# Expert stage of a gated cross-attention layer: two words per row moved by another VectorE instruction, and a weight load issued by another engine

## The chip, the core and the metric

The kernel runs on one core of one Trainium2 chip. The metric is the device time of one execution in microseconds (us). The engines are TensorE (PE, with its weight loads as PEld), VectorE (DVE), ScalarE (ACT), GpSimd (POOL) and SyncE (SP), which here only issues DMAs.

## The reference

Two layers with residuals. The first is a masked cross attention, the second a mixture of eight experts of which each token takes two:

```python
x = x + tanh(g_xattn[0]) * xattn(layernorm(x), ctx, ctx, mask, ...)
x = x + tanh(g_ffn[0])   * ffn(layernorm(x), ...)

# ffn
bids = sigmoid(x @ conf_w.T + conf_b) * wealth          # E = 8
top_bids, selected = top_k(bids, 2)
combine = sum(one_hot(selected) * softmax(top_bids)[..., None])
ffn_e(x) = (silu(x @ gate_w[e].T) * (x @ up_w[e].T)) @ down_w[e].T
output = sum_e ffn_e(x) * combine[..., e]
```

There are 16 x 128 = 2048 tokens of width 256; an expert's inner width is 1024. All data is fp32.

## The kernel before

**Two stages.** The first stage does the attention and the routing, and writes each token's normalized row twice into a table in DRAM (`expert_rows`), sorted by expert. A row has 258 words: 256 values, the routing weight, and the token's number. The second stage, from about 177 us on, goes through the experts e = 0 to 7 and in each through blocks of 128 rows; the number of blocks is read from a register. In this data the eight experts have 1, 1, 2, 1, 15, 1, 1 and 17 blocks, 39 in all.

**One block on TensorE.** `x_transposed(n+1)` (L1064, into `ps_x`) turns the next block's rows in the middle of block n. `gate_up(c)` (L1074, `ps_g` and `ps_u`) does the gate and up products of one half of the inner width in three passes (high by high, low by high, high by low). `act_transposed` (L1080) turns the activations of the half before, and `down` (L1089, L1090, L1092, into `ps_y`) multiplies by the down weights. The order in a block is gate_up(0), act_transposed(1), down(0), gate_up(1), x_transposed(n+1), act_transposed(0), down(1). Both `down` calls of block n work on block n-1's activations, or half of them, so they have their operands early. The next block's gate_up(0) waits for `x_ok`, which VectorE gives after `x_lo`.

**The other engines in a block.** ScalarE does silu (L1151), the high parts `x_hi` (L1147) and `a_hi` (L1155) and half of y (L1160). VectorE does act = silu times up (L1227), then in `x_rest(n+1)` first the move of the row's two extra words into a ring (`meta`, L1220) and then `x_lo` (L1222), then `a_lo` (L1231) and y (L1238). GpSimd (`scatter`) takes the token numbers out of `meta` (L1291), copies y (L1292) and adds the rows to the output by an indirect DMA (L1275).

**Weights.** An expert's gate and up weights (2 MB) and down weights (1 MB) are loaded into `raw[slot]`, slot = e mod 2, and split into a high and a low part. In the first block of expert e: ScalarE rounds the high part of expert e+1's gate and up weights in four pieces (L112, `w_hi`), and VectorE forms the low part from two SBUF tensors (L116, `w_lo<-raw,w_hi`); ScalarE rounds expert e's own down weights in two pieces (L112, `w_dn`), and GpSimd forms their low part, again from two SBUF tensors (L116, `w_dn<-raw,w_dn`), counting `dn_split`.

**SyncE's queue.** For each block SP waits until `xb` has been transposed and its two words are moved (`xt_ps`, `meta_ok`), then loads the next block's rows (L1026, 129 KB). In an expert's first block it then writes padding rows for the next expert (L88), waits until VectorE has split expert e's gate and up weights (L1031), and loads expert e+2's gate and up weights into the slot that this frees (L93, 2 MB). The down weights of expert e+1 (L97, 1 MB) are issued by ScalarE in the first block of e, between rounding the first down piece and the second silu, after a wait that the slot's down weights (those of e-1) are all split: `dn_split >= 2e + 1`.

Of the kernel before, what the change touches and what calls it, by code (L numbers as in the profile page):

```python
# [13 lines left out]
B, S, DM, H = 16, 128, 256, 8  # L14
# [9 lines left out]
ROW = DM + 2  # L24
# [3 lines left out]
GU_PIECES, DN_PIECES = GU // PIECE, DN // PIECE  # L28
# [7 lines left out]
ALU, ACT = mybir.AluOpType, mybir.ActivationFunctionType  # L36
# [907 lines left out]
def phase_b(nc, b_ctx, g):  # L944
# [3 lines left out]
    load_gu, load_dn, gu_piece, dn_piece, round_piece, rest_of_piece = (g[n] for n in (  # L948
        "load_gu", "load_dn", "gu_piece", "dn_piece", "round_piece", "rest_of_piece"))
    gu_ld, dn_ld, gu_hi, gu_split, dn_hi, dn_split = (g[n] for n in (  # L950
        "gu_ld", "dn_ld", "gu_hi", "gu_split", "dn_hi", "dn_split"))
# [8 lines left out]
    meta, silu, a_hi, a_lo = (early[n] for n in ("meta", "silu", "a_hi", "a_lo"))  # L960
    xb = sb("xb", [P, ROW])
# [53 lines left out]
    def pairs_before(e, slot):  # L1015

        return (e - slot) // 2

    def count(eng, g):
        return eng.snap(g, min_val=E, max_val=2 * T // P + E)  # L1020

    def sync(sp):
        def load(n, row):
            sp.wait_ge(xt_ps, n + 1)
            sp.wait_ge(meta_ok, n + 1)
            sp.dma_start(xb[:, :], xs[bass.ds(row, P), :]).then_inc(xb_ld, 16)  # L1026

        def waits(*pairs):
            for s, n in pairs:
                sp.wait_ge(s, n)  # L1030
                sp.nop(nofuse=True)  # L1031

        def before(e):
            sp.wait_ge(pad_in, 16 * (e + 1))
            sp.nop(nofuse=True)

        def body(n, slot, e, j, has_next, in_first):
            load(n, sp.snap(e * REGION + j * P, min_val=0, max_val=E * REGION - P))
            with in_first():
                if has_next[0]:  # L1040
                    pad(sp, e + 1)
                if has_next[1]:
                    waits((gu_split, GU_PIECES * (e + 1)), (gu_ld[slot], 16 * (pairs_before(e, slot) + 1)))
                    load_gu(sp, e + 2, slot)

        g = over_blocks(sp, body, before)
        load(count(sp, g), 0)
        sp.wait_ge(xb_ld, 16 * (count(sp, g) + 1))
        sp.nop(nofuse=True)
# [92 lines left out]
    def scalar(act):  # L1142
        at, turn = ring(act, "meta_act", META, META - 1)

        def x_part(n):
            act.wait_ge(xt_ps, n + 2)
            act.activation(x_hi[:, :, :].rearrange("p k s -> p (k s)"), ps_x[:, 0:DM], ACT.Copy).then_inc(x_hi_ok, 1)  # L1147

        def gate(n, c):
            act.wait_ge(gu_ps, 2 * n + c + 1)  # L1150
            act.activation(silu[c][:, :], ps_g[c][:, :], ACT.Silu).then_inc(silu_ok, 1)  # L1151

        def a_part(c, at_count):
            act.wait_ge(at_ps, at_count)
            act.activation(a_hi[c][:, :, :].rearrange("p k s -> p (k s)"), ps_t[c][:, :], ACT.Copy).then_inc(a_hi_ok, 1)  # L1155

        def y(n):
            act.wait_ge(yb_ps, n + 1)
            w = meta[:, bass.ds(at(), 1), 0:1].rearrange("p a b -> p (a b)")
            act.activation(y_part[:, :], ps_y2[:, DM:2 * DM], ACT.Copy, scale=w).then_inc(part_ok, 1)  # L1160
            turn()

        act.wait_ge(init_ok, 1)
        act.activation(silu[0][:, :], act_s[1][:, :], ACT.Silu).then_inc(silu_ok, 1)
        act.wait_ge(ctrl_ok, 1)
        x_part(0)

        def round_gu(e, slot, pieces):
            act.wait_ge(gu_ld[slot], 16 * (pairs_before(e, slot) + 1))
            for i in pieces:  # L1170
                round_piece(act, gu_piece(slot, i), gu_hi)

        def round_dn(e, slot, pieces):
            act.wait_ge(dn_ld[slot], 16 * (pairs_before(e, slot) + 1))
            for i in pieces:
                round_piece(act, dn_piece(slot, i), dn_hi)

        def body(n, slot, e, j, has_next, in_first):
            if has_next[0]:
                with in_first():  # L1180
                    act.wait_ge(left_a, 1)
                    round_gu(e + 1, 1 - slot, range(GU_PIECES // 2))
            gate(n, 0)
            a_part(1, 2 * n + 1)
            with in_first():
                if has_next[0]:
                    round_gu(e + 1, 1 - slot, range(GU_PIECES // 2, GU_PIECES))
                round_dn(e, slot, range(DN_PIECES // 2))
                if has_next[0]:
                    act.wait_ge(dn_split, DN_PIECES * e + 1)  # L1190
                    load_dn(act, e + 1, 1 - slot)
            gate(n, 1)
            x_part(n + 1)
            a_part(0, 2 * n + 2)
            with in_first():
                round_dn(e, slot, range(DN_PIECES // 2, DN_PIECES))
            y(n)

        g = over_blocks(act, body)
        n = count(act, g)  # L1200
        a_part(1, 2 * n + 1)
        y(n)

    def vector(dve):
        at, turn = ring(dve, "meta_dve", META, META - 1)
        to, turn_to = ring(dve, "meta_to", META, 0)
        y_at, turn_y = ring(dve, "y_dve", YRING, YRING - 1)
        zero = sem("zero")
        dve.sem_inc(meta_ok, 1)
        dve.tensor_copy(meta[:, META - 1, 1:2], pad_id[:, :]).then_inc(zero, 1)  # L1210
        fill = [meta[:, :, 0], act_s[1][:, :], a_hi[0][:, :, :].bitcast(F32), a_lo[0][:, :, :].bitcast(F32)]
        for ap in fill:
            dve.memset(ap, 0.0).then_inc(zero, 1)
        dve.wait_ge(zero, len(fill) + 1)
        for s in (act_ok, a_ok, yb_ok, init_ok):
            dve.sem_inc(s, 1)

        def x_rest(n):
            dve.wait_ge(x_hi_ok, n + 1)
            dve.tensor_copy(meta[:, bass.ds(to(), 1), :].rearrange("p a b -> p (a b)"), xb[:, DM:ROW]).then_inc(meta_ok, 1)  # L1220
            turn_to()
            dve.tensor_tensor(x_lo[:, :, :].rearrange("p k s -> p (k s)"), ps_x[:, 0:DM],  # L1222
                              x_hi[:, :, :].rearrange("p k s -> p (k s)").bitcast(F32), ALU.subtract).then_inc(x_ok, 1)

        def times_up(n, c):
            dve.wait_ge(silu_ok, 2 * n + c + 2)
            dve.tensor_tensor(act_s[c][:, :], silu[c][:, :], ps_u[c][:, :], ALU.mult).then_inc(act_ok, 1)  # L1227

        def a_rest(c, a_count):
            dve.wait_ge(a_hi_ok, a_count)  # L1230
            dve.tensor_tensor(a_lo[c][:, :, :].rearrange("p k s -> p (k s)"), ps_t[c][:, :],  # L1231
                              a_hi[c][:, :, :].rearrange("p k s -> p (k s)").bitcast(F32), ALU.subtract).then_inc(a_ok, 1)

        def y(n):
            dve.wait_ge(part_ok, n + 1)
            dve.wait_ge(y_copied, n + 1)
            w = meta[:, bass.ds(at(), 1), 0:1].rearrange("p a b -> p (a b)")
            dve.scalar_tensor_tensor(y_ring[:, bass.ds(y_at(), 1), :].rearrange("p a b -> p (a b)"), ps_y2[:, 0:DM], w,  # L1238
                                     y_part[:, :], ALU.mult, ALU.add).then_inc(yb_ok, 1)
            turn()  # L1240
            turn_y()

        x_rest(0)

        def rest_of_gu(e, slot, pieces):
            for i in pieces:
                dve.wait_ge(gu_hi, GU_PIECES * e + i + 1)
                rest_of_piece(dve, gu_piece(slot, i), gu_split)

        def body(n, slot, e, j, has_next, in_first):  # L1250
            if has_next[0]:
                with in_first():
                    rest_of_gu(e + 1, 1 - slot, range(GU_PIECES // 2))
            times_up(n, 0)
            a_rest(1, 2 * n + 1)
            if has_next[0]:
                with in_first():
                    rest_of_gu(e + 1, 1 - slot, range(GU_PIECES // 2, GU_PIECES))
            times_up(n, 1)
            x_rest(n + 1)  # L1260
            a_rest(0, 2 * n + 2)
            y(n)

        g = over_blocks(dve, body)
        n = count(dve, g)
        a_rest(1, 2 * n + 1)
        y(n)

    def gpsimd(pool):
# [42 lines left out]
        pool.nop(nofuse=True)  # L1312

    return {"sync": sync, "tensor": tensor, "scalar": scalar, "vector": vector, "gpsimd": gpsimd}


# [42 lines left out]
```

## Time and profile before

| | us |
|---|---|
| three runs | 573.37, 577.25, 579.39 (median 577.25) |
| profiled execution, its own time | 573.88 |
| its span, first to last instruction | 572.1 |
| PE busy | 508.0 (89%) |
| DVE busy | 285.0 (50%) |
| ACT busy | 250.9 (44%) |
| POOL busy | 209.6 (37%) |

Busy times are sums over the whole span; the two stages have different limits. The expert stage takes about 395 us of it. A block in the middle of a long expert takes 9.53 us from one block's first matmul to the next one's.

### The profile page before, as it was taken

To read this page: it belongs to the slowest core of one execution; us is meant where nothing else is said; L and a number is where in the kernel's file an instruction comes from. 1 tells how busy PE (TensorE), PEld (TensorE's weight loads), DVE (VectorE), ACT (ScalarE), POOL (GpSimd) and SP (SyncE) were. 2 spreads that over 40 slices of the span, in tenths; PEclk is the share of its full clock that TensorE was granted. 3 is DMA by queue.
4 is the path that set the end of the run, shared out by engine and by line. 5 is a ranking of instruction groups with operands and counts; after the bars stand their busy time and mean duration, and the time that the engine had idled before them with its cause. 6 is when DMAs were issued, how large, how long until landed. Compare 5 with 4: busy or idle time off the path is not lost.

```text
span 572.1 us, 12012 instructions
## 1 busy us (share of the span) xinstructions
PE 508.0 (89%) x3223; PEld 417.3 (73%) x3224; DVE 285.0 (50%) x708; ACT 250.9 (44%) x660; POOL 209.6 (37%) x238
## 2 busy tenths in 40 slices
PE   4899998999823989899999999998999999999990
PEld 3677777777612878778888888887788888888870
DVE  1656777776662784943333333349333333333330
ACT  1467666765612874832323232357423232323220
POOL 6221545644262674742121212138722121212121
PEclk9999999999965999999999999999999999999996
DMA  8543222211125885821111112174111112111111
GB/s 276 200 150 120 67 76 75 76 56 39 39 102 191 290 292 193 292 58 28 28 28 28 28 28 28 28 208 150 28 28 28 28 28 28 28 28 28 28 20 18
DMA packets 27003, 49.86 MB, mean 87 GB/s; under 512 B 3296, under 2 KB 23904, under 8 KB 24928
## 3 DMA queue, kind: packets, MB, share of 16 engines
q1 hardware_dynamic: 17968, 32.18, 16.7%
q0 software_dynamic: 7296, 9.47, 9.6%
q10 hardware_dynamic: 1712, 7.88, 4.3%
q8 instruction: 13, 0.21, 0.1%
q14 instruction: 14, 0.11, 0.1%
HBM read 36.76 MB, written 12.75 MB: 87 GB/s over the span
## 4 chain that ended last, share of the span: by engine, by line
PE 76%; DVE 6%; issue 6%; ACT 5%; DMA 3%; POOL 2%; SPq 0%; DVEq 0%; POOLq 0%; ACTq 0%
PE ps_g L1074 19%; PE ps_u L1074 19%; PE ps_y L1090 11%; PE ps_t L1080 5%; PE ps_y L1089 5%; PE bank L555 3%; ACT pr L459 3%; DVE qk_t L701 2%; PE bank L578 2%; POOL expert_rows L408 2%; PE bank L545 2%; PE bank L538 2%; PE ps_s L571 1%; PE bank L607 1%; PE ps_x L1064 1%
## 5 line engine op out<-in xcount | busy, mean ns | idle before, releaser
L1227 DVE TENSOR_TENSOR act_s<-silu,ps_u 128x512 f32<-128x512 f32 x76 | 52.1, 686 | 176.8 <-ACT silu L1151 176.8
L1151 ACT ACTIVATE silu<-ps_g 128x512 f32<-128x512 f32 x76 | 45.4, 597 | 190.5 <-PE ps_u L1074 190.5
L1090 PE MATMUL ps_y<-w_dn,a_hi 128*128 (+1 forms) x312 | 117.8, 406 | 1.0 <-DVE y_ring L1238 1.0
L1291 POOL CAST ids<-meta 128x1 int32 x39 | 10.2, 261 | 201.0 <-DVE y_ring L1238 191.3
L1089 PE MATMUL ps_y<-w_dn,a_lo 128*128 (+1 forms) x273 | 79.6, 292 | 0.0
L1275 POOL DMA_INDIRECT out<-y_out,ids x40 | 64.2, 1604 | 30.7 <-POOL y_out L1292 30.4
L1074 PE MATMUL ps_g<-w_hi,x_hi 128*128 128x512 f32 x152 | 62.3, 410 | 8.1 <-DVE x_lo L1222 8.1
L1090 PEld LDWEIGHTS ps_y<-w_dn,a_hi 128*128 128x128 f32 x312 | 58.8, 189 | 9.8 <-DVE y_ring L1238 1.2
L1074 PE MATMUL ps_u<-w_hi,x_hi 128*128 128x512 f32 x152 | 60.7, 400 | 0.0
L1074 PE MATMUL ps_g<-w_hi,x_lo 128*128 128x512 f32 x152 | 60.7, 399 | 0.0
L1074 PE MATMUL ps_u<-w_lo,x_hi 128*128 128x512 f32 x152 | 60.5, 398 | 0.0
L1074 PE MATMUL ps_g<-w_lo,x_hi 128*128 128x512 f32 x152 | 60.5, 398 | 0.0
L1074 PE MATMUL ps_u<-w_hi,x_lo 128*128 128x512 f32 x152 | 60.2, 396 | 0.0
L1089 PEld LDWEIGHTS ps_y<-w_dn,a_lo 128*128 128x128 f32 x273 | 51.4, 188 | 1.8
L1231 DVE TENSOR_TENSOR a_lo<-ps_t,a_hi 128x512 fp32r<-128x512 f32 x77 | 52.4, 681 | 0.1
L116 POOL TENSOR_TENSOR w_dn<-raw,w_dn 128x1024 fp32r<-128x1024 f32 x16 | 42.8, 2683 | 23.1 <-ACT w_dn L112 23.1
L459 ACT ACTIVATE pr<-ps_s,ntop 128x128 f32<-128x128 f32 x128 | 45.0, 377 | 10.8 <-DVE ntop L706 10.8
L1155 ACT ACTIVATE a_hi<-ps_t 128x512 fp32r<-128x512 f32 x77 | 46.2, 601 | 0.0
L1080 PE MATMUL ps_t<-ident,act_s 128*128 128x128 f32 x308 | 46.1, 272 | 0.0
L1080 PEld LDWEIGHTS ps_t<-ident,act_s 128*128 128x128 f32 x308 | 37.2, 140 | 5.3
L1074 PEld LDWEIGHTS ps_g<-w_hi,x_hi 128*128 128x128 f32 x152 | 28.7, 189 | 16.3 <-DVE x_lo L1222 10.7
L116 DVE TENSOR_TENSOR w_lo<-raw,w_hi 128x1024 fp32r<-128x1024 f32 x28 | 34.3, 1265 | 7.2 <-ACT w_hi L112 7.1
(155 smaller groups left out, 910.7 us busy)
## 6 DMA issues: line engine op xcount, KB each, us to landing
raw<-in_w_experts SPq DMA_DIRECT2D x8, 2048.0 KB, 8.2
raw<-in_w_experts ACTq DMA_DIRECT2D x7, 1024.0 KB, 5.0
xb<-expert_rows SPq DMA_DIRECT2D x39, 129.0 KB, 2.0
x_all<-in_x SPq DMA_DIRECT2D x16, 128.0 KB, 3.4
out<-x SPq DMA_DIRECT2D x16, 128.0 KB, 1.7
ctx_s<-in_ctx_t SPq DMA_DIRECT2D x15, 128.0 KB, 2.3
expert_rows<-pad_rows SPq DMA_DIRECT2D x8, 129.0 KB, 2.6
mask_s<-in_mask SPq DMA_DIRECT2D x8, 128.0 KB, 2.6
```

Of the source, the lines that this page charges most:

```text
L116: eng.tensor_tensor(lo, src, hi.bitcast(F32), ALU.subtract).then_inc(done, 1)
L459: ins = act.activation(pr[:, b % 2, h, :], ps_s[:, j, m * S:(m + 1) * S], ACT.Exp, bias=ntop[:, b % 2, h:h + 1], accum_out=rsum[:, b % 2, ...
L555: ins = pe.matmul(ps_qk[:, m, :], wq_s[:, kk, m * P:(m + 1) * P], xn_t[:, b % 2, kk, :], start=(kk == 0), stop=(kk == KD - 1))
L1074: ins = pe.matmul(bank[:, :], x_part[:, kk, :], w_part[:, at:at + CH], start=(i == 0), stop=(i == len(passes) - 1))
L1080: ins = pe.transpose(ps_t[c][:, n * P:(n + 1) * P], act_s[c][:, n * P:(n + 1) * P], ident[:, :])
L1089: pe.matmul(ps_y2[:, 0:DM], a_lo[c][:, n, :], w[:, 0:DM], start=False, stop=False)
L1090: ins = pe.matmul(ps_y2[:, :], a_hi[c][:, n, :], w, start=(k == 0), stop=(k == KI - 1))
L1151: act.activation(silu[c][:, :], ps_g[c][:, :], ACT.Silu).then_inc(silu_ok, 1)
L1155: act.activation(a_hi[c][:, :, :].rearrange("p k s -> p (k s)"), ps_t[c][:, :], ACT.Copy).then_inc(a_hi_ok, 1)
L1227: dve.tensor_tensor(act_s[c][:, :], silu[c][:, :], ps_u[c][:, :], ALU.mult).then_inc(act_ok, 1)
L1231: dve.tensor_tensor(a_lo[c][:, :, :].rearrange("p k s -> p (k s)"), ps_t[c][:, :], a_hi[c][:, :, :].rearrange("p k s -> p (k s)").bitcast( ...
L1275: pool.indirect_dma_start(out[:, :], bass.IndirectOffsetOnAxis(ap=ids[:, 0:1].bitcast(U32), axis=0), y_out[:, :], None, compute_op=ALU.add ...
```

## The change

The two words of a row are moved by a tensor-tensor maximum of the words with themselves, in place of a copy. The load of the next expert's down weights leaves ScalarE's program and stands in SyncE's, in an expert's first block behind the load of the gate and up weights, with the same wait on `dn_split`. SyncE comes to it for each of e = 0 to 6.

```diff
@@ sync, body @@
                 if has_next[1]:
                     waits((gu_split, GU_PIECES * (e + 1)), (gu_ld[slot], 16 * (pairs_before(e, slot) + 1)))
                     load_gu(sp, e + 2, slot)
+                if has_next[0]:
+                    waits((dn_split, DN_PIECES * e + 1))
+                    load_dn(sp, e + 1, 1 - slot)
@@ scalar, body @@
                 round_dn(e, slot, range(DN_PIECES // 2))
-                if has_next[0]:
-                    act.wait_ge(dn_split, DN_PIECES * e + 1)
-                    load_dn(act, e + 1, 1 - slot)
@@ vector, x_rest @@
             dve.wait_ge(x_hi_ok, n + 1)
-            dve.tensor_copy(meta[:, bass.ds(to(), 1), :].rearrange("p a b -> p (a b)"), xb[:, DM:ROW]).then_inc(meta_ok, 1)
+            dve.tensor_tensor(meta[:, bass.ds(to(), 1), :].rearrange("p a b -> p (a b)"), xb[:, DM:ROW], xb[:, DM:ROW],
+                              ALU.max).then_inc(meta_ok, 1)
```

## Rows read from the trace of the kernel before

**Rows 1.** The page's first line: span and instructions.

```profile
span 572.1 us, 12012 instructions
```

**Rows 2.** Windows table (start:end, length, busy of each engine, clock, DMA share, GB/s).

```profile
255.00:369.00 114.00, 114.00 (x599) 95.15 (x598) 41.10 (x85) 34.67 (x72) 25.24 (x36) 1.00 0.17 28
...
237.00:238.00 1.00, 1.00 (x6) 0.77 (x6) 1.00 (x1) 0.84 (x1) 1.00 (x2) 1.00 1.04 442
```

**Rows 3.** Table of waits, 165 to 425 us: total us, times, longest.

```profile
PE ps_g L1074 <- DVE x_lo L1222: 8.1, 8, 1.8
```

**Rows 4.** PE timeline: block starts that waited (start, length, [idle before <- releaser]).

```profile
180.97 0.79 PE L1074 MATMUL ps_g<-w_hi,x_hi 128*128 128x512 f32 x1 [1.31 <-DVE x_lo L1222]
...
203.97 0.50 PE L1074 MATMUL ps_g<-w_hi,x_hi 128*128 128x512 f32 x1 [0.96 <-DVE x_lo L1222]
...
214.73 0.50 PE L1074 MATMUL ps_g<-w_hi,x_hi 128*128 128x512 f32 x1 [0.98 <-DVE x_lo L1222]
...
246.08 0.50 PE L1074 MATMUL ps_g<-w_hi,x_hi 128*128 128x512 f32 x1 [0.51 <-DVE x_lo L1222]
```

**Rows 5.** DVE timeline: the two-word copy, twice held and once not.

```profile
202.23 1.36 DVE L1220 COPY meta<-xb 128x2 f32 x1
...
233.66 1.74 DVE L1220 COPY meta<-xb 128x2 f32 x1
...
283.71 0.16 DVE L1220 COPY meta<-xb 128x2 f32 x1
```

**Rows 6.** POOL timeline: the first down split of expert 1.

```profile
200.36 3.20 POOL L116 TENSOR_TENSOR w_dn<-raw,w_dn 128x1024 fp32r<-128x1024 f32 x1
```

**Rows 7.** POOL timeline: both down splits of experts 3 and 5 together.

```profile
231.94 5.79 POOL L116 TENSOR_TENSOR w_dn<-raw,w_dn 128x1024 fp32r<-128x1024 f32 x2 [1.97 <-ACT w_dn L112]
...
387.27 5.67 POOL L116 TENSOR_TENSOR w_dn<-raw,w_dn 128x1024 fp32r<-128x1024 f32 x2 [2.07 <-ACT w_dn L112]
```

**Rows 8.** Instructions of the tile raw: ns min/median/max; then two from DVE's timeline.

```profile
L116 DVE TENSOR_TENSOR w_lo<-raw,w_hi x28: 1205/1216/1831, 182.3 to 397.4; 128x1024 fp32r<-128x1024 f32 x28
...
236.99 1.83 DVE L116 TENSOR_TENSOR w_lo<-raw,w_hi 128x1024 fp32r<-128x1024 f32 x1 [0.27 <-ACT w_hi L112]
...
392.27 1.76 DVE L116 TENSOR_TENSOR w_lo<-raw,w_hi 128x1024 fp32r<-128x1024 f32 x1 [0.34 <-ACT w_hi L112]
```

**Rows 9.** DVE timeline: one instruction with a PSUM input, one small tensor-tensor.

```profile
167.05 0.16 DVE L839 TENSOR_TENSOR rows<-wrec,ratio 128x2 f32<-128x2 f32 x1
...
235.65 0.67 DVE L1231 TENSOR_TENSOR a_lo<-ps_t,a_hi 128x512 fp32r<-128x512 f32 x1
```

**Rows 10.** SP timeline: row loads of three blocks that follow an expert's first block.

```profile
193.28 0.34 SPq L1026 DMA_DIRECT2D xb<-expert_rows  x1
...
203.91 0.33 SPq L1026 DMA_DIRECT2D xb<-expert_rows  x1
...
235.72 0.33 SPq L1026 DMA_DIRECT2D xb<-expert_rows  x1
```

**Rows 11.** DMA issues of those three loads (size, us from issue to landing), same order.

```profile
xb<-expert_rows SPq DMA_DIRECT2D x1, 129.0 KB, 5.8
...
xb<-expert_rows SPq DMA_DIRECT2D x1, 129.0 KB, 6.4
...
xb<-expert_rows SPq DMA_DIRECT2D x1, 129.0 KB, 5.5
```

**Rows 12.** PE timeline: the transposes that use those three loads.

```profile
200.80 0.38 PE L1064 MATMUL ps_x<-ident,xb 128*128 128x128 f32 x2
...
211.53 0.38 PE L1064 MATMUL ps_x<-ident,xb 128*128 128x128 f32 x2
...
243.35 0.38 PE L1064 MATMUL ps_x<-ident,xb 128*128 128x128 f32 x2
```

**Rows 13.** The page's DMA issues: weight loads, KB each, median us to landing.

```profile
raw<-in_w_experts SPq DMA_DIRECT2D x8, 2048.0 KB, 8.2
raw<-in_w_experts ACTq DMA_DIRECT2D x7, 1024.0 KB, 5.0
```

## The prediction

> **What bounds the kernel now.** The page's first line gives the span that the sum must come back to, 572.1 us [rows 1]; the profiled execution's own time is 573.88 us, 1.8 us more. The change touches only the expert stage, so the next view is the table of windows there. In the middle of a long expert TensorE is busy for 114.00 of 114.00 us at a granted clock of 1.00 [rows 2]: no instruction of another engine sets the time there, and nothing that makes VectorE, ScalarE or SyncE shorter can bring anything in such blocks. What can be won lies where TensorE waits. The table of waits for 165 to 425 us names one wait that belongs to this change: the first gate matmul of a block waits for `x_lo` 8 times, 8.1 us in all [rows 3]. On PE's timeline the first of these, 1.31 us, is the start of the stage, where everything is waited for; the other seven, 6.8 us together, stand at the end of the first block of each of the experts 0 to 6, with 0.96, 0.98 and 0.51 us among them [rows 4].
>
> VectorE's timeline shows what makes `x_lo` late. The two-word copy ahead of it takes 0.16 us in a quiet block, but 1.36 and 1.74 us in two of the seven first blocks [rows 5]. On POOL's timeline, at the same moments, the first down split is running: it starts at 200.36 and ends at 203.56 [rows 6], and the copy that began at 202.23 ends at 203.59. There are seven such pairs, one for each of the experts 0 to 6, and each copy ends so, 0.03 to 0.04 us after the split. So the copy doesn't work for 1.4 us, it stands until GpSimd's instruction is over. Most of TensorE's 6.8 us comes from this; it is the whole prize of the change's first part.
>
> **Part one, the copy becomes a maximum.** Without a hold the new instruction costs what the old one did: a tensor-tensor on 128x2 took 0.16 us on this core [rows 9], the copy 0.16 [rows 5]. So 32 of the 39 blocks change by nothing, and were it a few tens of ns longer, VectorE's slack in those blocks hides it: PE never waits there [rows 2].
>
> What matters is whether the new form is held as well. The trace has a tensor-tensor on VectorE with both inputs in SBUF, in the same blocks: the low part of the gate and up weights, `w_lo<-raw,w_hi`. Its median is 1.216 us, its maximum 1.831 [rows 8]. The long one begins at 236.99; GpSimd's down splits of that time run until 231.94 + 5.79 = 237.73 [rows 7], and 237.73 + 1.09 = 238.82 is where it ends. A second begins at 392.27 and ends at 394.03; GpSimd's splits end at 387.27 + 5.67 = 392.94, again 1.09 us before. Both began to stream when GpSimd was done. So an SBUF-and-SBUF tensor-tensor of VectorE is held by exactly this GpSimd instruction, as the copy is. An instruction of VectorE that takes one input from PSUM is not: `a_lo`, from 235.65, took 0.67 us [rows 9] with the second split running beside it. The maximum reads `xb` twice, both times from SBUF, so it is like `w_lo`, not like `a_lo`.
>
> Its cost is thus bounded by 0 (held as long as the copy) and by minus 6.8 us (never held). I take 0, because the row of the like operands shows the hold.
>
> **Part two, the down weights from SyncE.** What ScalarE saves is one DMA issue and one wait in seven blocks. Behind them on ScalarE stands the second silu, which in these blocks waits for TensorE's up product; that cover makes the saving nothing. Without it the saving would be seven issues of 0.34 us at most, taking SP's issue of a DMA as the measure [rows 10], 2.4 us.
>
> What SyncE takes on is more. It comes to the new wait in an expert's first block, right behind the 2 MB load, and behind it stand the next block's 129 KB of rows (L1026). Two things happen to those rows. First, the wait: it holds SP until GpSimd has made the previous expert's second down split. Where the previous expert has one block, that is late: for expert 4 it is 237.73 [rows 7], while the rows were issued at 235.72 [rows 10]; so they are issued about 3 us later, with two DMA issues to make. Second, the queue: the rows now stand behind 3 MB and not 2. Three places have little slack, the first blocks of experts 1, 2 and 4. Before, the rows land at 193.28 + 5.8 = 199.1, 203.91 + 6.4 = 210.3 and 235.72 + 5.5 = 241.2 [rows 10, 11]; the transposes that need them begin at 200.80, 211.53 and 243.35 [rows 12]. The slack is 1.7, 1.2 and 2.1 us. (In the others the 2 MB are long through, or there are none.)
>
> What the megabyte ahead adds: at least 1.05 MB at the best rate of a window here, 442 GB/s [rows 2], 2.4 us; by the medians, a 2 MB load lands in 8.2 us and a 1 MB load in 5.0 [rows 13], so another megabyte in line is 3.2; at most its own 5.0, as if it only began when the rest was done. The transfers already used the same engines in those windows, which speaks for the lower values: I take 2.8, between the first two. The rows are then late by 1.1, 1.6 and 0.7 us. But a late transpose moves PE, ScalarE and VectorE together, and GpSimd's first split, which holds the copy, isn't moved: lateness and hold overlap, and only the longer counts. PE waits 0.96, 0.98 and 0.51 us at the ends of those blocks already [rows 4]. What is left over is 0.1 + 0.6 + 0.2 = 0.9 us. With 2.4 it is 0.0 + 0.2 + 0.0 = 0.2; with 5.0 it is 2.3 + 2.8 + 2.4 = 7.5.
>
> The Trainium skill's page "DMA: Bandwidth & Descriptors", under "Issuing engines are not separate DMA queues", says that DMAs started by different engines run on the same 16 engines and interleave, and that the issuer only matters for its own issue time. By that the second part costs nothing. The trace agrees for the megabytes, but the order of the rows behind a load on one issuer shows in their 5.5 to 6.4 us [rows 11].
>
> The sum: 573.88 + 0 + 0 + 0.9 = 574.8 us for the profiled execution. Its time is at the low end of what is shown; the mean of its time and the three runs (573.37, 577.25, 579.39) is 575.97, the median of the three 577.25. For a run of which I don't know where in that spread it falls I add to the mean: 576.9.
>
> **The rivals.**
>
> *The hold is gone.* The maximum isn't held, TensorE's waits of 6.8 us go, and the late rows are no longer covered. For it speaks that the change replaces just the instruction that stands; against it the two held `w_lo` [rows 8]. Gain 6.8, given back 1.1 + 1.6 + 0.7 = 3.4: 573.88 - 3.4 = 570.5 on the profiled basis, 572.6 on the mean; with no lateness at all 567.1 and 569.2. It would be over 1% (5.8 us) only if the rows are hardly late. The Trainium skill's page "VectorE: DVE Perf Modes", under "Why tensor_tensor can't do 2×_2P or 4×", says that a copy can use both SBUF ports for one tensor and a tensor-tensor cannot; by that alone one would expect this case, but the held `w_lo` shows that leaving that mode isn't enough.
>
> *The rows are late.* Slower: the place is the transposes in the first blocks of experts 1, 2 and 4, the price 7.5 us when the megabyte costs its own 5.0 us. With a megabyte that costs p, what is left over is (p - 1.7 - 0.96) + (p - 1.2 - 0.98) + (p - 2.1 - 0.51) = 3p - 7.45 where all three are over their cover: it begins at p = 2.2, in expert 2's place, and reaches 1% (5.8 us) at p = 4.4. For it speaks that SP's new wait postpones the issue; against it that the engines have room. Profiled basis 581.4, mean 583.5.
>
> *Nothing moves.* The rows come in time behind the hold, and the change is 0.0 to 0.2 us: 573.9 and 576.0. It lies within the forecast's own range.
>
> **How the numbers follow.** Held and nearly covered (forecast, with the third rival in it): 0.74, its own range 573.5 to 580, the spread of the runs shown. Hold gone: 0.14. Rows late by much: 0.12. Range 8 in 10: 570 to 582; it takes in the middle of the first rival and most of the way to the second. About 1% is what a measurement here can tell from no change. Faster by over 1%: 0.08, about half of the first rival and a little spread. Slower by over 1%: 0.11, most of the second. Within 1%: 0.81.
>
> **What would show it.** Right: the seven maxima of first blocks still last 0.8 to 1.8 us and end 0.03 us after a down split of GpSimd; PE's waits for `x_lo` stay near 6.8 us or shrink only by what moves into waits for `xb`; the rows of experts 1, 2 and 4 land 2 to 3 us later. Wrong on part one: no maximum over 0.2 us in a first block. Wrong on part two: PE's transposes wait for the `xb` DMA by over 2 us, or the rows land no later than before.

## The result, and the profile after

The changed kernel takes 579.6 us (median of 14 runs, 576.5 to 586.8), the kernel before, run beside it, 573.8 us (14 runs, 572.7 to 579.4): a ratio of 1.0091, interval 1.0067 to 1.0116. By the ratio that is 5.2 us slower; 576.9 us had been forecast, which was meant as next to no change. The ratio is taken from the fast runs alone, without that of 586.8 us, so it is not the ratio of the two medians. The profiled execution took 582.1 us.

The page of the changed kernel, first line and weight loads [rows 1, 13]:

```profile
span 579.4 us, 12017 instructions
...
raw<-in_w_experts SPq DMA_DIRECT2D x8, 2048.0 KB, 8.4
raw<-in_w_experts SPq DMA_DIRECT2D x8, 1024.0 KB, 8.3
```

The megabyte now lands 8.3 us after its issue, not 5.0: it mostly stands behind the 2 MB. Next the instructions of the tile `meta` (ns min/median/max), then one pair from DVE's and POOL's timelines [rows 5, 7]:

```profile
L1220 DVE TENSOR_TENSOR meta<-xb x39: 146/154/1737, 179.9 to 560.4; 128x2 f32 x39
```

```profile
214.83 1.48 DVE L1220 TENSOR_TENSOR meta<-xb 128x2 f32 x1
...
233.93 6.16 DVE L116 TENSOR_TENSOR w_lo<-raw,w_hi 128x1024 fp32r<-128x1024 f32 x1
...
240.61 0.15 DVE L1220 TENSOR_TENSOR meta<-xb 128x2 f32 x1
```

```profile
212.96 3.32 POOL L116 TENSOR_TENSOR w_dn<-raw,w_dn 128x1024 fp32r<-128x1024 f32 x1 [2.10 <-ACT w_dn L112]
...
229.38 1.21 POOL L1292 CAST ids<-meta 128x1 int32 x1 [7.94 <-DMA out<-y_out,ids]
...
233.90 5.09 POOL L116 TENSOR_TENSOR w_dn<-raw,w_dn 128x1024 fp32r<-128x1024 f32 x2
```

The maximum is held as the copy was: 214.83 + 1.48 = 216.31, and GpSimd's first split ends at 212.96 + 3.32 = 216.28. Its longest is 1.74 us, as before. Five of the seven moves in first blocks are held; at experts 1 and 3 the move comes after the splits and takes 0.16 and 0.15 us. That the first part won nothing is shown by e1 below.

The second part cost time. SP's timeline in the first block of expert 1, the sizes and landings of the last two, and SP's own waits (total, times, longest) [rows 10, 11]:

```profile
190.17 0.34 SPq L93 DMA_DIRECT2D raw<-in_w_experts  x1
194.97 0.33 SPq L97 DMA_DIRECT2D raw<-in_w_experts  x1
197.23 0.34 SPq L1026 DMA_DIRECT2D xb<-expert_rows  x1
```

```profile
raw<-in_w_experts SPq DMA_DIRECT2D x1, 1024.0 KB, 7.6
xb<-expert_rows SPq DMA_DIRECT2D x1, 129.0 KB, 5.7
```

```profile
SPq L1031 <- POOL w_dn L116: 22.8, 3, 12.0
```

The rows of the next block leave at 197.23 and not at 193.28 [rows 10]. The last line is the new wait: SP stands for GpSimd's second split, which ends at 194.76 here. From its end it is 0.2 us to the issue of the megabyte and another 2.26 us to the rows, because SP goes through the end of one expert's loop and the start of the next. Before, the same way from the 2 MB load to the rows took 2.27 us.

TensorE's timeline and waits [rows 3, 4, 12], and the windows around the longer stall:

```profile
202.96 0.44 PE L1067 MATMUL ps_x<-ident,xb 128*128 128x128 f32 x2 [2.84 <-DMA xb<-expert_rows]
...
205.83 0.49 PE L1077 MATMUL ps_g<-w_hi,x_hi 128*128 128x512 f32 x1 [0.60 <-issue]
...
241.15 0.79 PE L1077 MATMUL ps_g<-w_hi,x_hi 128*128 128x512 f32 x1 [5.16 <-DVE x_lo L1223]
```

```profile
PE ps_x L1067 <- DMA xb<-expert_rows: 14.4, 2, 11.6
...
PE ps_g L1077 <- DVE x_lo L1223: 10.1, 7, 5.2
```

```profile
236.00:238.00 2.00, 0.00 (x0) 0.00 (x0) 2.00 (x1) 0.84 (x3) 2.00 (x2) 1.00 0.01 2
238.00:240.00 2.00, 0.00 (x0) 0.00 (x0) 2.00 (x1) 1.80 (x2) 0.99 (x1) 0.71 0.00 0
240.00:242.00 2.00, 0.85 (x2) 0.76 (x3) 2.00 (x6) 0.00 (x0) 0.00 (x0) 0.50 0.62 123
242.00:244.00 2.00, 2.00 (x6) 1.52 (x6) 2.00 (x3) 0.00 (x0) 1.68 (x2) 0.50 0.70 287
244.00:246.00 2.00, 2.00 (x7) 1.56 (x6) 0.34 (x1) 0.00 (x0) 1.23 (x2) 0.58 1.08 459
```

Two things cost time in this execution. At 202.96 PE has waited 2.84 us for late rows (11.6 us of the 14.4 is the start of the stage, as before). At 241.15 it has waited 5.16 us for `x_lo`: VectorE's second `w_lo` piece, running from 233.93, stood through both of GpSimd's splits (233.90 + 5.09 = 238.99, and 1.09 more to stream is 240.08). It had begun 0.03 us after the first split. In the kernel before the same piece began 0.02 us ahead of that split (231.94, [rows 7]) and ran unheld:

```profile
231.92 1.22 DVE L116 TENSOR_TENSOR w_lo<-raw,w_hi 128x1024 fp32r<-128x1024 f32 x1
```

While TensorE still waits, from about 238.8, its granted clock is 0.50, the lower level of 1.2 GHz, and stays so until about 245.7. From one `x_hi` to the next the two blocks grew from 10.18 to 12.97 us and from 11.54 to 16.97 us, 8.2 us together; the span grew by 7.3. Counted by causes, PE's waits for rows grew by 3.0 us (11.4 before), those for `x_lo` by 2.0 [rows 3], the stop at 205.83 is 0.6, and the 4.5 us of work at 0.50 behind the stall cost an estimated 2.3 us, half of them: 7.9 us.

### The profile page after: what moved, and what is told of

It is laid out like the page before. It is cut to its first block, busy times and chain, and to the rows that moved or that the text cites. A ratio compares the mean times of both kernels' runs of the same rounds, so it can differ in the third digit from the quotient of the medians.

```text
span 579.4 us, 12017 instructions
## 1 busy us (share of the span) xinstructions
PE 509.9 (88%) x3223; PEld 417.7 (72%) x3224; DVE 287.2 (50%) x708; ACT 251.4 (43%) x660; POOL 210.5 (36%) x238
## 3 DMA queue, kind: packets, MB, share of 16 engines
q1 hardware_dynamic: 18976, 39.52, 19.9%
## 4 chain that ended last, share of the span: by engine, by line
PE 73%; issue 6%; DVE 6%; ACT 5%; POOL 4%; DMA 3%; SPq 1%; DVEq 1%; POOLq 0%; ACTq 0%
PE ps_g L1077 18%; PE ps_u L1077 18%; PE ps_y L1093 11%; PE ps_t L1083 5%; PE ps_y L1092 5%; PE bank L555 3%; ACT pr L459 3%; DVE qk_t L701 2%; PE bank L578 2%; POOL expert_rows L408 2%; PE bank L545 2%; PE bank L538 2%; PE ps_s L571 1%; PE ps_x L1067 1%; PE bank L607 1%
## 5 line engine op out<-in xcount | busy, mean ns | idle before, releaser
L1292 POOL CAST ids<-meta 128x1 int32 x39 | 11.6, 297 | 206.4 <-DVE y_ring L1239 187.7
L1276 POOL DMA_INDIRECT out<-y_out,ids x40 | 62.9, 1572 | 30.7 <-POOL y_out L1293 30.4
L116 DVE TENSOR_TENSOR w_lo<-raw,w_hi 128x1024 fp32r<-128x1024 f32 x28 | 38.8, 1428 | 7.3 <-ACT w_hi L112 7.0
```

Of the source, the lines that this page charges most:

```text
L116: eng.tensor_tensor(lo, src, hi.bitcast(F32), ALU.subtract).then_inc(done, 1)
L1276: pool.indirect_dma_start(out[:, :], bass.IndirectOffsetOnAxis(ap=ids[:, 0:1].bitcast(U32), axis=0), y_out[:, :], None, compute_op=ALU.add ...
```

## The experiments

Two theories run through the expectations. L: SyncE issues the next rows late, and that is the loss. R: the late rows, and besides them a race between VectorE's pieces with two SBUF inputs and GpSimd's splits, which VectorE now loses for two splits in a row. In the first expectations Q is SyncE's load as the cause and M the maximum. All ratios are to the kernel before, run beside each.

| run | us | ratio, interval |
|---|---|---|
| e1 maximum alone | 574.6 | 1.0006 [0.9979, 1.0033] |
| e2 SyncE's load alone | 582.4 | 1.0132 [1.0092, 1.0171] |
| e3 SyncE's wait alone | 576.3 | 1.0035 [1.0008, 1.0062] |
| e4 before, move behind x_lo | 573.6 | 0.9987 [0.9959, 1.0015] |
| e5 SyncE loads early | 584.2 | 1.0162 [1.0133, 1.0190] |
| e7 early, move behind x_lo | 577.4 | 1.0058 [1.0029, 1.0088] |
| e8 changed, move behind x_lo | 578.9 | 1.0089 [1.0072, 1.0106] |
| e9 changed, second split later | 580.4 | 1.0132 [1.0094, 1.0170] |
| e10 before, both splits later | 579.2 | 1.0093 [1.0078, 1.0107] |
| e11 early, second split later | 578.1 | 1.0077 [1.0049, 1.0106] |
| e12 before, second split later | 574.2 | 1.0007 [0.9988, 1.0026] |
| e13 half by each | 579.6 | 1.0109 [1.0070, 1.0148] |
| e14 before, move on ScalarE | 573.1 | 0.9975 [0.9954, 0.9996] |
| e15 changed, move on ScalarE | 581.4 | 1.0113 [1.0071, 1.0155] |
| e16 changed, PE kept busy | 578.3 | 1.0068 [1.0036, 1.0100] |
| e17 e14, second split later | 576.4 | 1.0037 [1.0015, 1.0058] |

**Which part (e1, e2, e3).** e1 is the kernel before with the last hunk of the change; e2 has the first two hunks and keeps the copy; e3 keeps the load on ScalarE and gives SyncE only the wait:

```diff
@@ e3: sync, body @@
                     load_gu(sp, e + 2, slot)
+                if has_next[0]:
+                    waits((dn_split, DN_PIECES * e + 1))
```

> The kernel before with the maximum alone; ScalarE still issues the down weights. Theory Q (the loss is SyncE's load: rows of the next block late, and through the fuller DMA queue GpSimd late): ratio 1.000, within 0.3%; the seven maxima of first blocks still last 0.8 to 1.8 us, PE waits for x_lo about 6.8 us beside the 1.3 at the start. Rival M (the maximum costs it, by another hold on VectorE or GpSimd): ratio 1.007 to 1.012, and VectorE's low-part pieces held for several us. If the hold were gone: 0.988.

> The kernel before with SyncE's load of the down weights alone; the copy stays. Theory Q: ratio 1.007 to 1.012, PE waits 2 to 3 us for the rows in expert 1's first block. Rival M: 1.000.

> The kernel before with SyncE waiting in an expert's first block for the previous expert's down splits, as in the changed kernel, but ScalarE issues the load as before. If the late issue of the rows is what costs (Q by the wait): expert 1's rows are issued some 3 us later and land near their use at about 200.8 us, ratio 1.002 to 1.006. If it is the megabyte ahead of them in SyncE's queue (Q by the queue): they still land in time, ratio 1.000.

The maximum alone is neutral, and PE's waits for `x_lo` are as before (8.1 us, 8 times); the load alone has the whole loss. The wait alone has about 2 us of it, less than the load. The landings of the rows in e3 say why; in order the rows of the first blocks of experts 1, 2 and 4, issued at 196.71, 207.96 and 239.80:

```profile
xb<-expert_rows SPq DMA_DIRECT2D x1, 129.0 KB, 5.5
...
xb<-expert_rows SPq DMA_DIRECT2D x1, 129.0 KB, 2.7
...
xb<-expert_rows SPq DMA_DIRECT2D x1, 129.0 KB, 2.8
```

Counted from the 2 MB load ahead of them, the three leave 6.6, 7.1 and 5.0 us behind it, where it was 2.2 to 2.3 before. In the last two the 2 MB are nearly through by then, so the rows land fast. In the first, ScalarE issued its megabyte at 196.54, 0.17 us ahead of the rows, and they took 5.5 us, as behind SyncE's own megabyte (5.7). So here it is not the issuer's queue that counts but whether a megabyte was issued just ahead. The Trainium skill's page "DMA: Bandwidth & Descriptors", under "Issuing engines are not separate DMA queues", says that DMAs of all issuers share the 16 engines and that the issuer only matters for its own time of issuing; this row agrees. In e2 and the changed kernel SP's program puts the megabyte ahead of the rows each time; in e3 it came ahead of them at expert 1 alone.

The price of this, from the issue of the 2 MB to the landing of the rows, over the 8.07, 8.58 and 7.66 us before:

| | expert 1 | expert 2 | expert 4 |
|---|---|---|---|
| e3, wait alone | 4.0 | 1.2 | 0.1 |
| e2, wait and load | 4.3 | 3.9 | 3.9 |
| changed kernel | 4.7 | 4.1 | 2.7 |
| e13, wait and half the load | 3.8 | 2.8 | 1.5 |

At experts 2 and 4 the wait alone is thus worth 1.2 and 0.1 us, and SyncE's megabyte behind it 2.7 and 3.8 us more (e2 over e3). At expert 1 the two are not parted. In the changed kernel's profiled execution the wait at expert 4 was met at once, as the 2 MB were late themselves: the rows left 1.77 us behind them, sooner than before, and took 8.6 us to land.

e2's profiled execution (577.4 us, the shortest of its six) shows the late rows without a fall of the clock, which stands at 1.00 from 186 to 430 us:

```profile
PE ps_x L1067 <- DMA xb<-expert_rows: 15.7, 4, 11.4
PE ps_g L1077 <- DVE x_lo L1222: 6.4, 6, 1.7
```

Waits for rows grew by 4.3 us, those for `x_lo` shrank by 1.7, and 0.6 us is a stop like that at 205.83 above: 3.2 us, where the span grew by 3.4 to 575.5.

**The changed kernel again (e6).** One more profiled execution:

> The changed kernel, a second look. Theory L: PE waits 2 to 3 us for the rows of the block behind expert 1's first, as in the first look. If the 5 us hold of VectorE's low-part piece in expert 3's block is part of the rule, it is there again; if it comes from an order that turns from run to run, the look is 3 to 5 us shorter without it.

583.3 us, with other stalls: PE waited 1.91, 2.62 and 1.62 us for rows in the blocks of experts 1, 2 and 4, the clock was at 0.50 from 220 to 222 us, right behind the second, and `x_lo` of expert 3's block came only 1.74 us late. Late rows are in both executions; the hold through two splits is not (the longest `w_lo` pair here, at expert 1, takes 4.54 us).

**The move away from the hold (e4, e8, e14, e15).** In e4 (kernel before) and e8 (changed kernel, with its maximum) the move stands behind `x_lo`; in e14 (before) and e15 (changed) ScalarE makes it:

```diff
@@ e4, e8: vector, x_rest (e14, e15: without the added lines) @@
             dve.wait_ge(x_hi_ok, n + 1)
-            dve.tensor_copy(meta[...], xb[:, DM:ROW]).then_inc(meta_ok, 1)
-            turn_to()
             dve.tensor_tensor(x_lo[...], ps_x[:, 0:DM], x_hi[...], ALU.subtract).then_inc(x_ok, 1)
+            dve.tensor_copy(meta[...], xb[:, DM:ROW]).then_inc(meta_ok, 1)
+            turn_to()
@@ e14, e15: scalar, x_part @@
             act.activation(x_hi[...], ps_x[:, 0:DM], ACT.Copy).then_inc(x_hi_ok, 1)
+            act.activation(meta[...], xb[:, DM:ROW], ACT.Copy).then_inc(meta_ok, 1)
```

> The kernel before with the two-word copy behind x_lo in VectorE's program and not ahead of it. If PE's seven waits come from the hold of the copy: they go, 6.8 us less, ratio 0.988 to 0.990, the copies still last 0.8 to 1.8 us. If PE waits for something else that only shows at the same time (GpSimd's down split itself, y): ratio 1.000.

> The changed kernel with the maximum behind x_lo. Theory L (late rows set the blocks behind experts 1 and 4): 1.003 to 1.008 against before, PE still waits 2 to 3 us for rows. Rival (the loss is the held maximum, made worse by lateness): 1.000 or less.

> The kernel before with the move of the two words done by ScalarE right behind x_hi, a fourth way to do it, and none by VectorE. R: x_lo follows x_hi at once, the waits of [rows 5] (6.8 us) go; GpSimd's splits come no later than before, so PE waits for them at most 0.4 us in five to eight blocks as when the move stood behind x_lo: 568 to 573 us, ratio 0.990 to 0.999. If the held VectorE piece only moves on to w_lo, the time is as with the move behind x_lo, ratio 0.996 to 1.002.

> The changed kernel with the move on ScalarE. If the late rows carry the whole loss, this stands 0.8 to 1.2% above e14, with PE's waits for rows of 1.5 to 3 us at experts 1, 2 and 4 and none for x_lo over 1 us. If the hold of VectorE's move or the race for the port carries it, the two come within 0.3% of one another.

PE's waits in e14, then the one for rows in e15:

```profile
PE ps_x L1064 <- DMA xb<-expert_rows: 12.0, 1, 12.0
...
PE ps_g L1074 <- DVE x_lo L1222: 3.5, 2, 2.5
PE ps_y L1090 <- POOL w_dn L116: 1.9, 5, 0.4
```

```profile
PE ps_x L1067 <- DMA xb<-expert_rows: 19.9, 6, 11.5
```

By the difference of the ratios SyncE's load costs 1.02% with the move behind `x_lo` (e8, e4) and 1.38% with the move on ScalarE (e15, e14), against 0.85% with the maximum in its place (the change, e1). With no move held on VectorE the loss is not smaller (e15 was expected 0.8 to 1.2% above e14), and in e15 PE waits 19.9 - 11.5 = 8.4 us for rows: the late rows carry most of it; two waits for `x_lo`, of 1.6 and 1.8 us, are left there. The other half of the reading: of the 6.8 us of waits that left with the held move only 1.4 us (0.25% in e14) came back as time. PE now waits for GpSimd's split instead (1.9 us in five blocks), and one `x_lo` is 2.5 us late because a `w_lo` piece from 394.03 stood through a split from 393.85 to 396.81 and ended 1.09 us later. Behind that stall the granted clock was 0.50 from 400 to 402 us and 0.65 in the mean from 402 to 404, some 3.4 us at the lower level, an estimated 1.7 us lost. 6.8 - 1.9 - 2.5 - 1.7 is 0.7 us, by which e14's profiled span is shorter (571.4). e14 is 0.25% faster than the kernel before, with an interval that ends at 0.04%.

**Rows in time (e5, e7, e11), and splits later (e9, e10, e12, e17).** In e5 SyncE loads expert e's own down weights in e's first block, behind the rows and ahead of the 2 MB, where the wait has long been met; ScalarE's load and the first stage's load for expert 0 are dropped there. e7 is e5 with the move behind `x_lo`. In the second hunk e10 has the wait ahead of both pieces, and e17, which is e14 else, waits for `x_ok` at n + 2.

```diff
@@ e5, e7, e11: sync, body @@
                 if has_next[0]:
                     pad(sp, e + 1)
+                waits((dn_split, DN_PIECES * e + 1))
+                load_dn(sp, e, slot)
                 if has_next[1]:
@@ e9, e11, e12: gpsimd, body @@
                 for i in range(DN_PIECES):
                     pool.wait_ge(dn_hi, DN_PIECES * e + i + 1)
+                    if i:
+                        pool.wait_ge(meta_ok, n + 3)
```

> SyncE loads all down weights, but each expert's own ones in its own first block, behind that block's rows and ahead of the gate and up weights, where the wait for the slot (expert e-2's splits) is long over; the first stage's load of expert 0's moves with it. ScalarE issues none. Theory L (the loss is that SyncE waits for GpSimd's split ahead of the next rows): rows land no later than before, PE doesn't wait for them, ratio 0.997 to 1.002. Rival Q (a megabyte more in SyncE's queue costs by itself): PE waits 1 us or more for rows in experts 1, 2 or 4, ratio over 1.005.

> The early load by SyncE with the two-word copy behind x_lo as well. Theory L and the hold off PE's path: ratio 0.990 to 0.998. If what the copy held comes back at GpSimd's down split or VectorE's low parts, as in the run with the copy moved alone: 0.997 to 1.001.

e5 does away with late rows (0.59 us of wait is left) and is the slowest of all. DVE's and POOL's timelines of e5:

```profile
239.22 4.51 DVE L1218 COPY meta<-xb 128x2 f32 x1
```

```profile
238.46 5.23 POOL L116 TENSOR_TENSOR w_dn<-raw,w_dn 128x1024 fp32r<-128x1024 f32 x2
```

The copy ends at 243.73, the second split at 243.69. In the kernel before, the split pair ran from 231.94 to 237.73, and the copy ended at 235.40, between the two [rows 5, 7]. PE waited 3.7 to 4.5 us for `x_lo` three times in e5. In e7 the holds go on to what comes next: a `w_lo` piece of 6.15 us from 398.13, and an `x_lo` that was 4.9 us late. So L falls as a full account of what a SyncE load can do, and e9 to e12 part the two splits.

> The changed kernel, in which GpSimd's second split of the down weights also waits until VectorE has moved the two words of the next block; so two splits can't follow each other while VectorE's pieces and the move wait for the port. Theory R (two losses: the late rows, and VectorE held through two splits in a row): no piece of w_lo and no move of over 3 us is left (4.5 to 7.3 us in the changed kernel and its relatives), PE's waits for x_lo of over 3 us go, the waits for the rows of experts 1, 2 and 4 stay at 2 to 3 us each, 574 to 578 us, a ratio of 1.001 to 1.007 to the kernel before. If the late rows are the whole loss, the ratio stays at 1.008 to 1.010; if the held VectorE is the whole loss, it falls below 1.000.

> The kernel in which SyncE loads each expert's own down weights early (rows in time, but VectorE held through two splits, 1.0162), with the second split after the move. R: the waits of 3.7 to 4.5 us for x_lo go with the holds of 4.5 us, and the ratio falls from 1.016 to at most 1.003. If it is the fuller DMA that costs the time, or the weights' later arrival, the ratio stays above 1.010 though the holds are gone.

> The kernel before, in which only the second split waits for the move. The move is then held at most by the first split: R expects most of the holds of 0.8 to 1.7 us gone, and the second split 0.2 to 1.8 us later without a wait of PE for it, 570 to 575 us, ratio 0.992 to 1.001. If the wait by itself costs GpSimd its cover, PE waits for w_dn and the ratio is above 1.003.

> The kernel before, in which both of GpSimd's down splits wait until VectorE has moved the two words. R: the move is no longer held (median and maximum both near 0.16 us instead of 1.74), the PE waits for x_lo of [rows 5] (6.8 us in all) go, and PE waits for GpSimd's splits instead, which end 2 to 3 us later, by 0.3 to 1.5 us in six to eight blocks: 569 to 575 us, ratio 0.990 to 1.002. If the hold is hidden by what comes next in any case, the ratio stays at 1.000 with both waits gone; if the splits come too late for the down projection, PE waits over 2 us for them in a block each, ratio over 1.003.

> The kernel before with the move on ScalarE (as e14), and GpSimd's second split of the down weights behind x_lo of the next block. If holds through two splits eat the gain of e14: no w_lo piece over 3 us, the 13.8 us block falls to about 10.5, PE waits for splits 0.4 to 0.9 us in five to eight blocks, 568 to 572 us, ratio 0.990 to 0.997. If the wait puts the second split on PE's path (as both splits did, 1.25 us in eight blocks), the ratio is 1.000 to 1.006.

In e11 the copies of over 3 us are gone and half of the loss with them, 1.0162 to 1.0077: there the hold was real, though most of what it cost may be the lower clock behind the stalls (see e16). It stays 0.8% slower, more than R allowed; which part of the earlier load does that is open. In the changed kernel the same edit (e9) brings nothing back: 1.0132, against R's 1.001 to 1.007. Its rows still come late (waits of 1.40 and 1.55 us in the profiled execution), and no wait for `x_lo` there is over 1.8 us, though one `w_lo` piece of 3.40 us is left. So in the changed kernel it is the late rows, and the two-split hold adds no loss that the runs can tell. In the kernel before the edit is neutral (e12); against R's expectation the holds stay (longest copy 1.75 us, PE's waits for `x_lo` 8.3 us), as the first split alone makes them. Both splits later (e10) loses 0.9%: the copy is never held, and PE waits for GpSimd instead:

```profile
PE ps_y L1090 <- POOL w_dn L116: 9.9, 8, 1.3
```

e17's edit does not part the splits: with the move gone, `x_lo` comes so early that the wait is met at once; `w_lo` pairs of 5.0 us remain, and it is 0.4% slower, against 0.990 to 0.997 expected.

**What makes the rows late, and the clock (e13, e16).** In e13 SyncE loads the second half behind its wait, and ScalarE the first half where it loaded the whole before.

```diff
@@ e13: sync, body @@
-                    load_dn(sp, e + 1, 1 - slot)
+                    load_dn(sp, e + 1, 1 - slot, (1,))
@@ e16: tensor, body, before x_transposed(n + 1) @@
+            with in_first():
+                for _ in range(8):
+                    pe.transpose(ps_x[:, 0:P], ident[:, :], ident[:, :])
```

> The changed kernel with SyncE loading only the second half megabyte of the next expert's down weights, behind the same wait, and ScalarE the first half where the kernel before issued the whole. If the wait sets the rows' time, they are issued as late as in the changed kernel (197.2 us at expert 1, 193.3 before) and land at most 1 us sooner: PE's waits for rows stay at 1.5 to 3 us, ratio 1.006 to 1.012. If the megabyte ahead of them sets it, they land 2 us or more sooner, the waits fall under 1 us, ratio 1.000 to 1.005.

> The changed kernel with eight more transposes of the identity on PE ahead of the rows' in each expert's first block (about 8 x 0.22 = 1.8 us a block, in eight blocks; nothing reads what they write). If the half clock after the wait is a large part of the loss: waits for rows shrink from 2 to 3 us to about 1 us, no slice near them stands at 0.50, and late blocks get no longer (13 us), while blocks whose rows are in time get 1.8 us longer; in all 578 to 586 us with runs closer together than 576 to 587. If the clock has no part in it, late blocks stay as long as well, but slices at 0.50 appear as before.

With half the megabyte the rows of expert 1 leave as late as in the changed kernel (7.1 us behind the 2 MB load in both) and land 0.9 us sooner; the time is no better. ScalarE's half left at 197.50, 0.73 us ahead of the rows, so a whole megabyte was ahead of them there too. The wait sets when the rows leave; at experts 2 and 4, by the table above, the size ahead of them sets the rest.

e16 is undecided. The eight transposes took 0.9 us a block, not 1.8. PE's wait for rows shrank to 0.58 us, no slice stood at 0.50 there, and seven microseconds more of PE work cost nothing; but its interval overlaps that of the changed kernel, and an `x_lo` that was 3.67 us late (a move held through two splits, 4.51 us) was still followed by a clock of 0.50.

The mean granted clock of every run bounds what the clock can have cost. Twice what the mean lacks to 1, times the span, is the time at 0.50, and half of that time is the most that was lost by it; this is an estimate. The mean time at 0.50, the start of the stage included, is 35.9 us in the 102 runs of the kernel before beside the experiments, 38.3 in the 14 of the changed kernel, 39.6 in e2, 48.5 in e5, 37.8 in e11, 36.3 in e16 and 42.7 in e17. So the clock accounts for at most 1.2 us of the change's 5.2 and 1.9 of e2's 7.6. But it can be up to 6.3 of the 9.3 us of e5, 5.4 of the 6.1 that e11 wins back, and all that e17 lost.

## Why the prediction was wrong, point by point

**Held: the maximum, priced at 0.** The row of `w_lo` showed that a VectorE instruction with two SBUF inputs waits for GpSimd's split, and e1 measured 1.0006 with the same holds. The Trainium skill's page "SBUF — State Buffer", under "Who interferes with whom", says the same of two SBUF inputs against a GpSimd instruction that reads SBUF, and that the issue order decides who blocks. The trace agrees for one split: the `w_lo` piece that began 0.02 us ahead of it took 1.22 us, the one 0.03 us behind it was held. The holds through two splits do not follow from that: in e5 the copy had been waiting for 1.67 us when the second split began at 240.89, and was kept off all the same.

**Failed: the term p, the price of the megabyte and the wait, 2.8 us.** It measured 4.7, 4.1 and 2.7 us in the changed kernel and 4.3, 3.9 and 3.9 in e2; 3.9 in the mean, inside the bounds of 2.4 to 5.0 but not at the value taken. The forecast's own formula gives 3 x 3.9 - 7.45 = 4.3 us with it, 0.7%, in place of 0.9 us. The step went wrong twice. It let the wait ride along: "about 3 us later, with two DMA issues to make" was written down and then not added, and the wait alone is worth 1.2 and 0.1 us at experts 2 and 4 (e3), with 4.0 at expert 1, where ScalarE's megabyte came just ahead. And it took the megabyte too low: 2.7 and 3.8 us at experts 2 and 4, where 2.8 was taken for all three. "The transfers already used the same engines in those windows, which speaks for the lower values" was the wrong reason to choose by: the rows stand behind the same wait as the megabyte, so it goes ahead of them each time. The sign that the prediction named for being wrong on this part, a wait of over 2 us for rows, is there with 2.84 us.

**Partly held: lateness and hold overlap.** At expert 1 the rows were 2.84 us late and PE's stop ahead of the next gate product shrank from 0.96 to 0.60 us; so the cover was worth 0.4 us of the 0.96 assumed. The 4.3 us of the formula are thus not shown place by place: in this execution PE waited for rows at expert 1 alone.

**Left out.** A late block moves the next one's use: in the changed kernel expert 2's rows land 3.3 us later than before but PE, itself 2.1 us later, begins on them at 213.60, just as they land. On the other side stands the race for the same split: at expert 3 VectorE and GpSimd both came 2.0 us later than before, and their order turned by 0.05 us, which made the 5.16 us wait. And the clock: behind stalls of 1.8 us and more it was often at 0.50 for some 3 to 7 us, worth at most 1.2 us a run in the mean. These make the step from 4.3 to the measured 5.2 us and the runs' spread up to 586.8 plausible; beyond that bound they were not told apart.

**The basis.** The forecast stood on a mean of 576.0 us; its median over the 14 runs beside the changed kernel is 573.8. So 576.9 lies 2.7 us from the result only by luck: an error of +2.1 us in the basis offsets one of 4.9 us in the effect (5.8 between the medians, 0.9 forecast). The rival "rows are late" named the right place, queue and sign; it had 0.12 and deserved most of the chance. "The hold is gone" fell with e1, "nothing moves" with the ratio.

**The prize.** The 6.8 us of waits for `x_lo` were called the whole prize of the first part. e14 takes them away and gains 1.4 us: what stands behind them is GpSimd's split, the `w_lo` pieces and the clock behind one late piece.

## What to carry to other kernels

When a load with a wait is moved to a queue that also feeds the next block, price the wait first: how much later does the small transfer behind it leave, and what will then have been issued just ahead of it. Compare that with the slack of each use, one by one, by the upper bound where slack is a microsecond or two. And a wait of an engine is worth its removal only up to the next late operand; try the removal by a second way before counting on it.

## What was not expected of the hardware

A small load issued 0.17 us behind a megabyte of another engine's queue took 5.5 us to land, and 2.0 to 2.1 us with nothing ahead. Two GpSimd instructions in a row can keep a VectorE instruction off for both: 4.51 us for a copy that takes 0.16, 6.16 us for a `w_lo` piece that takes 1.22; at other times VectorE gets in between (1.74 us). What decides that is open; the length of the first split does not: 2.80 to 3.00 us ahead of the double holds (changed kernel, e5, e7, e16), 2.96 (e14), 3.32 (changed kernel) and 3.43 us (kernel before) where VectorE got in between. Whether a `w_lo` piece is held at all hangs on hundredths of a microsecond: in all 19 traces none that began ahead of a split, or within 0.01 us of its start, was held, and those that began 0.02 us or more into one stood to its end. TensorE's granted clock fell to 0.50 behind some stalls of 1.8 to 5 us (1.78 in e3, 1.97 in e13, 5.16 in the changed kernel) and not behind others (1.75 in the kernel before, 2.84 in the changed one).
